# Adding fp32 transposes and rounds of two chunks in the last stage of a graph-network and LSTM kernel

### What does this kernel compute?

```python
def _layernorm(x, axis=-1, eps=1e-05):
    m = jnp.mean(x, axis=axis, keepdims=True)
    v = jnp.var(x, axis=axis, keepdims=True)
    return (x - m) / jnp.sqrt(v + eps)

def _batchnorm(x, gamma, beta):
    mu = jnp.mean(x, axis=0)
    var = jnp.var(x, axis=0)
    return (x - mu) * jax.lax.rsqrt(var + EPS) * gamma + beta

def _L1_gnn_ref(features, A, W1, b1, g1, be1, W2, b2, g2, be2):
    ...
    agg = jnp.einsum('nm,bmd->bnd', A_hat, features)
    x = agg.reshape(-1, d)
    h = jax.nn.relu(_batchnorm(x @ W1.T + b1, g1, be1))
    out = h @ W2.T + b2
    out = _batchnorm(out, g2, be2)
    return out.reshape(b, n, -1)

x = _layernorm(x + _L0_gnn_ref(x, adj, ...), axis=-1)
x = _layernorm(x + _L1_gnn_ref(x, adj, ...), axis=-1)
```

### Which lines change?

The four products with the identity in the last stage become transposes (`is_transpose=True`) that add to the bank. The small tiles of the layer norm (mean and variance, root, reciprocal, shift) lie side by side for the ring of four chunks, so that one instruction reaches eight batches. The stage is worked in rounds: chunks 0 and 1 alone, then six rounds of two chunks, then chunks 14 and 15 alone. Each round has one root on ScalarE, one reciprocal on VectorE, and one negation and one shift on GpSimd. VectorE takes the statistics of the two chunks (the reciprocal of the round before between them), aggregates both, and then normalises its batches of the round before; ScalarE puts the root of the next round between the two chunks that it normalises. How far TensorE is ahead is not changed.

```diff
-        mean_var = [whole.tile(f"mean_var{k}", [128, NB, 2]) for k in range(RING)]
-        neg_mean, root, rstd, shift_row = (
-            [whole.tile(f"{n}{k}", [128, NB, 1]) for k in range(RING)] for n in ("neg_mean", "root", "rstd", "shift_row"))
+        mean_vars = whole.tile("mean_vars", [128, RING * NB, 2])
+        neg_means, roots, rstds, shift_rows = (
+            whole.tile(n, [128, RING * NB, 1]) for n in ("neg_means", "roots", "rstds", "shift_rows"))
+        mean_var, neg_mean, root, rstd, shift_row = (
+            [whole_ring[:, k * NB:(k + 1) * NB, :] for k in range(RING)]
+            for whole_ring in (mean_vars, neg_means, roots, rstds, shift_rows))
...
-        MIX, START, END_DVE, END_ACT = range(4)
+        ROUNDS = [(0,), (1,)] + [(c, c + 1) for c in range(SLOTS, CHUNKS - SLOTS, SLOTS)] + [(CHUNKS - 2,), (CHUNKS - 1,)]
...
+        def slots_of(r):
+
+            return slice(ROUNDS[r][0] % RING * NB, (ROUNDS[r][-1] % RING + 1) * NB)
+
+        def round_root(act, r):
+            act.wait_ge(var_out, CHUNKS + ROUNDS[r][-1] + 1)
+            here = slots_of(r)
+            nc.scalar.activation(roots[:, here, 0], mean_vars[:, here, 1], ACT.Sqrt, bias=eps[:, 0:1]).then_inc(root_out, 1)
+
+        def round_rstd(dve, r):
+            here = slots_of(r)
+            dve.wait_ge(root_out, CHUNKS - EARLY + r + 1)
+            nc.vector.reciprocal(rstds[:, here, 0], roots[:, here, 0]).then_inc(rstd_out, 1)
+
+        def round_shift(pool, r):
+            here = slots_of(r)
+            pool.wait_ge(var_out, CHUNKS + ROUNDS[r][-1] + 1)
+            nc.gpsimd.tensor_scalar(neg_means[:, here, 0], mean_vars[:, here, 0], -1.0, None, ALU.mult).then_inc(neg_out, 1)
+            pool.wait_ge(neg_out, CHUNKS + r + 1)
+            pool.wait_ge(rstd_out, CHUNKS - EARLY + r + 1)
+            nc.gpsimd.tensor_tensor(shift_rows[:, here, 0], neg_means[:, here, 0], rstds[:, here, 0], ALU.mult).then_inc(shift_out, 1)
+
+        def ln_by_act(act, shifts, k, rows_of, target_of, batches):
+            act.wait_ge(shift_out, shifts)
...
-            def third_pass(j):
-                if j + SCALED_BY_DVE < CHUNKS:
-                    scale_outputs(nc.gpsimd, j + SCALED_BY_DVE, scaled_by_pool)
-                c = at_chunk(j, END_DVE)
-                if c is not None:
-                    ln_shift(pool, CHUNKS + c, c % RING)
+            def third_pass(r):
+                for c in ROUNDS[r]:
+                    if c + SCALED_BY_DVE < CHUNKS:
+                        scale_outputs(nc.gpsimd, c + SCALED_BY_DVE, scaled_by_pool)
+                if r > 0:
+                    round_shift(pool, r - 1)
...
                 for b in range(NB):
                     last = nc.tensor.matmul(mix_rows(c)(b), o_all[:, c * COLS + b * T:c * COLS + (b + 1) * T], ident[:, :],
+                                            is_transpose=True,
                                             start=False, stop=b == NB - 1 or (c >= TAIL and b == MAIN - 1))
                 last.then_inc(mix_made, 1)
...
-            def third_pass(j):
-                c = at_chunk(j, END_ACT)
-                if c is not None:
-                    ring = c % RING
-                    if c >= TAIL:
-                        need(act, stored[ring], 16 * (c // RING))
-                    elif end_by_act(c) < NB:
-                        act.wait_ge(part_b, CHUNKS + parts_by_dve(c))
-                    else:
-                        need(act, stored[ring], 16 * (c // RING))
-                    ln_by_act(act, CHUNKS + c, ring, mix_rows(c), lambda b: normed[ring][:, b, :], range(end_by_act(c)))
-                    if c == CHUNKS - 1:
-                        act.wait_ge(part_a, CHUNKS + c + 1)
-                        act.dma_start(out_v[:, c * NB:c * NB + MAIN, :], normed[ring][:, 0:MAIN, :]).then_inc(stored[ring], 16)
-                c = at_chunk(j, START)
-                if c is not None:
-                    ln_root(act, CHUNKS + c, c % RING)
+            def normalise(r, c):
+                ring = c % RING
+                if c >= TAIL or end_by_act(c) == NB:
+                    need(act, stored[ring], 16 * (c // RING))
+                else:
+                    act.wait_ge(part_b, CHUNKS + parts_by_dve(c))
+                ln_by_act(act, CHUNKS + r + 1, ring, mix_rows(c), lambda b: normed[ring][:, b, :], range(end_by_act(c)))
+                if c == CHUNKS - 1:
+                    act.wait_ge(part_a, CHUNKS + c + 1)
+                    act.dma_start(out_v[:, c * NB:c * NB + MAIN, :], normed[ring][:, 0:MAIN, :]).then_inc(stored[ring], 16)
+
+            def third_pass(r):
+                done = ROUNDS[r - 1] if r > 0 else ()
+                alone = len(ROUNDS[r]) == 1 and len(done) < SLOTS
+                if alone:
+                    round_root(act, r)
+                for n, c in enumerate(done):
+                    normalise(r - 1, c)
+                    if n == 0 and not alone:
+                        round_root(act, r)
...
-            for j in range(CHUNKS + END_ACT):
-                third_pass(j)
+            for r in range(len(ROUNDS)):
+                third_pass(r)
+            normalise(len(ROUNDS) - 1, CHUNKS - 1)
...
-            def third_pass(j):
-
-                start, end = at_chunk(j, START), at_chunk(j, END_DVE)
-                if start is not None:
-                    k = start % RING
-                    dve.wait_ge(mix_made, start + 1)
-                    ln_stats(st[k], mix_rows(start))
-                if end is not None:
-                    ln_rstd(dve, CHUNKS + end, end % RING)
-                if start is not None:
-                    ln_aggr(dve, CHUNKS + start, start % RING)
-                if end is not None and end_by_act(end) < NB:
-                    e = end % RING
-                    need(dve, stored[e], 16 * (end // RING))
-                    dve.wait_ge(rstd_out, CHUNKS + end + 1 - EARLY)
-                    for b in range(end_by_act(end), NB):
-                        last = nc.vector.tensor_scalar(normed[e][:, b, :], mix_rows(end)(b), mean[e][:, b, 0:1], rstd[e][:, b, 0:1],
-                                                       ALU.subtract, ALU.mult)
-                    last.then_inc(part_b, 1)
+            def third_pass(r):
+                begun_now = ROUNDS[r] if r < len(ROUNDS) else ()
+                for n, c in enumerate(begun_now):
+                    dve.wait_ge(mix_made, c + 1)
+                    ln_stats(st[c % RING], mix_rows(c))
+                    if n == 0 and r > 0:
+                        round_rstd(dve, r - 1)
+                for c in begun_now:
+                    ln_aggr(dve, CHUNKS + c, c % RING)
+                if r > 0:
+                    if r == len(ROUNDS):
+                        round_rstd(dve, r - 1)
+                    for c in ROUNDS[r - 1]:
+                        normalise(r - 1, c)
+
+            def normalise(r, c):
+                if end_by_act(c) == NB:
+                    return
+                e = c % RING
+                need(dve, stored[e], 16 * (c // RING))
+                dve.wait_ge(rstd_out, CHUNKS - EARLY + r + 1)
+                for b in range(end_by_act(c), NB):
+                    last = nc.vector.tensor_scalar(normed[e][:, b, :], mix_rows(c)(b), mean[e][:, b, 0:1], rstd[e][:, b, 0:1],
+                                                   ALU.subtract, ALU.mult)
+                last.then_inc(part_b, 1)
...
-            for j in range(CHUNKS + END_DVE):
-                third_pass(j)
+            for r in range(len(ROUNDS) + 1):
+                third_pass(r)
```

More of the change, by code:

```diff
@@ L745, in scale_outputs @@
             engine.tensor_scalar(here, here, scale[:, 2, :], shift[:, 2, :], ALU.mult, ALU.add).then_inc(counter, 1)
-        def ln_by_act(act, n, k, rows_of, target_of, batches):
-            act.wait_ge(shift_out, n + 1)
+        def slots_of(r):
[17 more added lines that the diff above has]
+            act.wait_ge(shift_out, shifts)
             for b in batches:
@@ L845, in pool_gnn2 @@
             pool.wait_ge(bn2_done, 1)
-            for j in range(CHUNKS + END_DVE):
-                third_pass(j)
+            for r in range(len(ROUNDS)):
+                third_pass(r)
+            round_shift(pool, len(ROUNDS) - 1)
         def pe_gnn2(pe):
@@ L939, in act_ln_end @@
             k = c % RING
-            ln_by_act(act, c, k, lambda b: res[k][:, b, :], lambda b: x1[:, c * NB + b, :], BY_ACT)
+            ln_by_act(act, c + 1, k, lambda b: res[k][:, b, :], lambda b: x1[:, c * NB + b, :], BY_ACT)
         def act_aggregated(act, c):
```

### Where does the old version spend its time?

How to read it: one execution, slowest core, us unless ns; L and a number is a source line. 1 busy time by engine, 2 the same in 40 slices (tenths; PEclk the granted TensorE clock), 3 DMA queues, 4 the chain that set the end, 5 groups by cost and what they waited for, 6 DMA issues and landing times.

```text
span 431.9 us, 6044 instructions
## 1 busy us (share of the span) xinstructions
PE 412.1 (95%) x2009; PEld 322.3 (75%) x2009; DVE 347.5 (80%) x776; ACT 300.5 (70%) x559; POOL 117.9 (27%) x200
## 2 busy tenths in 40 slices
PE   8899999997999999999999999999988999999992
PEld 7688788875878889999998788777855665444792
DVE  2379998898897779778787666899987998588896
ACT  3376676676768668586766555864779998687297
POOL 2444400000000000000000000133676775598482
PEclk9999999999999999999999999999999999999998
DMA  5322211000000000000000000001102220000055
GB/s 187 114 97 99 74 56 42 2 0 2 0 1 2 0 2 0 0 2 1 2 0 0 2 0 2 1 16 34 49 24 68 80 73 2 0 1 2 11 186 194
DMA packets 8606, 15.41 MB, mean 36 GB/s; under 512 B 1152, under 2 KB 2048, under 8 KB 8576
## 3 DMA queue, kind: packets, MB, share of 16 engines
q1 hardware_dynamic: 7200, 12.39, 8.8%
q0 software_dynamic: 656, 2.10, 1.3%
q10 hardware_dynamic: 720, 0.55, 0.4%
HBM read 10.83 MB, written 4.19 MB: 35 GB/s over the span
## 4 chain that ended last, share of the span: by engine, by line
PE 61%; ACT 17%; DVE 17%; issue 4%; DVEq 0%; POOL 0%; ACTq 0%; POOLq 0%
PE bank L525 9%; PE bank L527 8%; PE bank L526 8%; PE bank L888 6%; PE bank L537 5%; PE bank L539 5%; PE bank L538 5%; ACT hid L960 4%; ACT x L750 3%; ACT normed L750 3%; PE bank L348 2%; PE bank L343 2%; PE bank L337 2%; DVE p_state L459 2%; DVE H_hi L463 2%
## 5 line engine op out<-in xcount | busy, mean ns | idle before, releaser
L581 ACT ACTIVATE gate<-bank,gate_bias 128x512 f32<-128x512 f32 (+1 forms) x182 | 114.6, 668 | 50.3 <-PE bank L539 50.2
L799 POOL TENSOR_TENSOR h_sum<-H_hi,H_lo 128x512 f32<-128x512 f32 x16 | 21.6, 1357 | 236.4 <-DVE H_lo L643 229.1
L525 PE MATMUL bank<-H_hi,w_hi 128*128 128x512 f32 (+1 forms) x182 | 71.2, 391 | 3.9 <-ACT p_gate L375 1.9
L527 PE MATMUL bank<-H_hi,w_lo 128*128 128x512 f32 (+1 forms) x182 | 70.5, 388 | 0.0
L526 PE MATMUL bank<-H_lo,w_hi 128*128 128x512 f32 (+1 forms) x182 | 70.5, 388 | 0.0
L611 DVE TENSOR_TENSOR cell_in<-gate,gate 128x512 f32<-128x512 f32 (+1 forms) x32 | 21.5, 672 | 35.7 <-ACT gate L581 35.7
L537 PE MATMUL bank<-state_hi,w_hi 128*128 128x512 f32 (+1 forms) x128 | 49.0, 383 | 0.0
L539 PE MATMUL bank<-state_hi,w_lo 128*128 128x512 f32 (+1 forms) x128 | 48.8, 381 | 0.0
L538 PE MATMUL bank<-state_lo,w_hi 128*128 128x512 f32 (+1 forms) x128 | 48.7, 380 | 0.0
L587 ACT ACTIVATE cell_tanh<-cell 128x512 f32<-128x512 f32 (+1 forms) x50 | 30.5, 610 | 19.5 <-DVE cell L621 17.7
L525 PEld LDWEIGHTS bank<-H_hi,w_hi 128*128 128x128 f32 x182 | 34.2, 188 | 12.0 <-ACT p_gate L375 2.3
(11 more groups left out here) (117 smaller groups left out, 880.0 us busy)
## 6 DMA issues: line engine op xcount, KB each, us to landing
xr<-in_x_dram SPq DMA_DIRECT2D x16, 256.0 KB, 2.7
xs<-in_x_dram SPq DMA_DIRECT2D x15, 256.0 KB, 2.7
out_dram<-normed SPq DMA_DIRECT2D x15, 256.0 KB, 2.0
w_nat<-in_Wih_dram POOLq DMA_DIRECT2D x4, 256.0 KB, 3.0
w_nat<-in_Whh_dram POOLq DMA_DIRECT2D x3, 256.0 KB, 3.1
xs<-in_x_dram ACTq DMA_DIRECT2D x1, 256.0 KB, 3.2
w1T<-in_W_dram POOLq DMA_DIRECT2D x1, 128.0 KB, 2.7
w2T<-in_W_dram POOLq DMA_DIRECT2D x1, 128.0 KB, 3.1
```

Of the source, the lines that this page charges most:

```text
L525: nc.tensor.matmul(ps, w_hi[p - 1][0][:, g, :], in_hi, start=True, stop=False)
L527: last = nc.tensor.matmul(ps, w_lo[p - 1][0][:, g, :], in_hi, start=False, stop=step == 0)
L581: nc.scalar.activation(gate[x][g][:, 0:n], gate_bank_of(x, g)[:, 0:n], FUNCS[g], bias=gate_bias[:, j:j + 1]).then_inc(gates_out[x], 1)
```

### How long did it take before?

| what | value |
|---|---|
| time, median of three runs | 433.36 us |
| time of the profiled execution / its span | 433.71 us / 431.9 us |
| busy in the whole span: PE, DVE, ACT, POOL | 412.1, 347.5, 300.5, 117.9 us |
| last stage (first product with the identity to the end of the span) | 403.7 to 431.9 us |
| busy in 409 to 415 us: PE, PEld, DVE, ACT, POOL (of 6.00) | 6.00, 5.60, 6.00, 5.95, 5.15 us |
| busy in 421 to 427 us: PE, PEld, DVE, ACT, POOL (of 6.00) | 3.14, 2.75, 5.88, 6.00, 2.72 us |
| start of the eight passes of L912 in successive chunks | 406.54, 407.89, 409.25, 410.60 us |
| start of the statistics of chunks 3, 5, 7, 9 | 409.01, 411.72, 414.42, 417.13 us |
| starts on VectorE in 409.79 to 410.50 us: reciprocal, aggregation, normalisation, next statistics | 409.79, 409.91, 410.21, 410.50 us |
| granted TensorE clock: 404 to 428, 428 to 430, 430 to 431.9 us | 1.00, 0.76, 0.50 |

### Faster or slower?

Slower: a run takes 1.6% more time than it did.

The changed kernel takes 440.18 us, the median of four runs (439.86 to 441.44), against 433.22 us before (432.9 to 433.7). The ratio is 1.0158, with a 95% interval of 1.0141 to 1.0175: slower by 7.0 us. The profiled execution, the slowest of the four, took 441.44 us, its span is 439.6 us. In it the last stage, from the first transpose at 404.86 us to the end, takes 34.7 us, where it took 28.2 us (403.73 to 431.9 us). It begins 1.1 us later than in the execution profiled before, ahead of the changed code. Most of that falls into one stretch: the granted clock was 0.50 from 106 to 109 us here and 1.00 there, and ScalarE's activations come 0.5 us later than before ahead of it (107.41 against 106.94 us) and 1.3 us later behind it (115.71 against 114.41 us).

A forecast was written before the change was run, and what follows sets the result against it. The prediction took waiting between engines in the last stage, chiefly a trip closing through TensorE, to bound the kernel. Its terms, +4.4 + 0.6 + 1.4 - 1.0 = +5.4 us, gave 438.8 us, range 436.2 to 441.6.

The forecast's parts named there:

- this ring: Last stage, trip through VectorE, ScalarE and TensorE: about 4.2 us where two chunks took 2.77 us, binding three rounds.
- The shorter ring: Last stage, a round bound only by root and reciprocal: about 3.3 us, 0.6 us more than before.
- A saved root: Last stage, ScalarE: six roots removed, at most 0.42 us each.
- four transposes in place of eight passes: Last products on TensorE: half the passes removed, four transposes taking 0.60 us, eight passes 1.05 us.
- the fall of the granted clock: Last stage, TensorE busy for under half of a round: some 2 us more likely if the clock falls, outside the sum.
- The start: Beginning of the last stage: the first rounds of two come about 1.4 us later.
- the quicker start and the single rounds at the end: Both ends of the last stage: together they give back about 1 us.
- +4.4 for three rounds: Last stage: the trip closing through TensorE binds three rounds, 3 x 1.45 = 4.4 us more.
- +0.6 for one: Last stage: one round bound only by root and reciprocal takes about 3.3 us, 0.6 us more.
- +1.4 for the start: Last stage: the first rounds of two come about 1.4 us later.
- -1.0 given back: Last stage: single rounds at the end and the quicker start save about 1 us.

### Why was the prediction right, and where its sum was short?

**The cause.** The change is slower because VectorE normalises its batch of an even chunk only at the end of a round, behind the statistics and aggregations of two chunks, while ScalarE may start that chunk only after it. With VectorE's normalisation moved directly behind the reciprocal, and all else of the change kept, the kernel took 434.81 us instead of 440.18 us, and the rounds 2.73 to 3.10 us instead of the 4.19, 5.08 and 3.96 us of the three long ones.

**Two rings.** The prediction said that the engines would stop overlapping and wait for each other in a ring, through VectorE's normalisation, ScalarE's three normalisations, TensorE's kept part and transposes, and the statistics of the round's second chunk, for about 4.2 us where two chunks had taken 2.77 us. The trace after shows 4.19 us for the first such trip and 3.96 us for the third, whose kept part is half as wide. With TensorE two chunks ahead instead of four, this ring was open: the round fell to 3.2 us and the kernel to 437.45 us. The shorter ring, through root and reciprocal, was put at 3.3 us; it measured 3.21 us. A saved root was put at 0.42 us at most, by its length in the trace before. There the next instruction of ScalarE starts 0.19 us behind the root, so six roots are worth about 1.1 us. The sum did not use this.

**The transposes.** The prediction counted on four transposes in place of eight passes, with no gain from that while the ring binds. With the transposes alone the kernel took 432.93 us, 0.9994 times the time before (0.998 to 1.0009), and with the rounds and the plain products 441.45 us. In the ring they are worth 0.44 us a trip: 4.63 us with eight passes, 4.19 us with four transposes, at the same clock. The Trainium skill, Perfetto Trace Analysis, section Transposes, advises a transpose over a standard matrix product; TensorE's time for them agrees (0.35 us from their start to the next product's instead of 0.81 us). With the transposes alone that gained 0.7 us at the start of the stage, where VectorE's first statistics wait for TensorE, and nothing in the steps behind it, where VectorE and ScalarE were busy for 3.94 to 4.00 of 4 us.

**The clock.** The prediction left the fall of the granted clock out of the sum and named some 2 us more if it came. It came: the granted clock is 1.00 in 412 to 416 us, where TensorE was busy for 1.96 of 4 us, and 0.55 in the 4 us behind it, so most of that stretch ran at the 1.2 GHz level. The trip there took 5.08 us instead of 4.19 us, so it cost 0.9 us, half of what was named. It is not the cause of the loss: with plain products in the same rounds the clock stayed at 1.00 through the three trips and the kernel was slower still, and with the transposes alone it stayed at 1.00 until 424 us in the profiled execution. A lower clock is seen without the rounds, too: of ten executions with the transposes alone three had a lower mean clock (0.989 instead of 0.993) and took 434.2 to 434.6 us, against 432.1 to 433.0 us. The Trainium skill, TensorE: Matmul & The Clock Gate, Part 4: PE-mode transpose, states that a transpose does not count as a busy TensorE in the way that other products do. The runs agree as far as they go, since among the two kernels with the long trips only the one with transposes lost the clock; but TensorE also worked less in that one, and no run separates the two.

**The start, the term that was too small.** The prediction put the first rounds 1.4 us later and let the quicker start and the single rounds at the end give back about 1 us. The first statistics do follow the first transposes sooner (0.70 us instead of 1.19 us), and the end is 0.65 us shorter, together 1.1 us. But VectorE's normalisation of chunk 2 comes 1.87 us later in spite of the quicker start, which is 2.4 us without it. About 1.2 us of that is again the late normalisation: with it moved directly behind the reciprocal, that of chunk 2 came 7.18 us behind the first transpose instead of 8.35 us. One part was not in the prediction: GpSimd scales both chunks of a round ahead of the shift (two instructions from 408.04 to 409.56 us), so the shift of chunk 1 came at 409.83 us although its reciprocal had started at 409.06 us, and ScalarE waited 0.53 us for it. No run took these scalings away, so this is read from the trace, and what the other parts of the 2.4 us are stays open.

**The sum.** Forecast 438.8 us, measured 440.18 us. The terms without the clock were +4.4 for three rounds, +0.6 for one, +1.4 for the start and -1.0 given back. By the trace they are +4.2 (5.1 less 0.9 of the clock), +0.4, +2.4 and -1.1, and +0.9 for the clock; another round gave back 0.2. That is 6.6 us of the 7.0 us.

### What carries over to other kernels?

When work is gathered into larger rounds to save small instructions, write down for each engine what it must wait for within a round and follow it round until it returns to its start: a round cannot be shorter than that trip, whatever the engines' busy times are. Put the step on which another engine waits as early in the round as its data allow; moving one instruction of 0.38 us in each round was worth 5.4 us here, while the six saved roots did not make up for the lost overlap. A lead in chunks (buffers ahead) has to be counted again when the order behind it changes: four chunks ahead in a ring of eight banks was enough for steps of one chunk and too much for rounds of two in this order.

### What did the runs show of the hardware?

Four adding fp32 transposes of 128x128 hold TensorE for 0.35 us from their start to the start of the next product (407.62 to 407.97 us after), where the eight passes of plain fp32 held it for 0.81 us (406.54 to 407.35 us before). A root over eight columns takes ScalarE as long as one over four (0.30 us both), and a reciprocal over eight 0.18 to 0.20 us instead of 0.16 to 0.18 us, so what sharing saves is the count and not the width.
